# Experts' way down with the weights standing and the activations moving

## The diff under test

Before, 128 tokens of the activations are the standing operand and the 256 output features of the weights move: 7 x 3 matmuls of 256 columns per tile, into sums by token. After, 128 output features of the weights stand and 448 tokens move: 3 x 2 x 2 matmuls per tile, into sums by output feature. The order of the three products puts the one with the activations' low half last, and only that one waits for it. The zeroing of the sums goes, since the first product starts them. At the end of a stage ScalarE and VectorE copy the sums to SBUF, TensorE turns them back in 14 transposes into the banks of gate and up, and VectorE adds them to `x`. One group of semaphores of the ternary feed-forward gets names of its own kind, shared with another stage.

```
@@ experts
-        yp = ps("yp", [128, 4, 2, D])
-
-        zero = sb("zero", [128, 512], F32R)
+        yp = ps("yp", [128, 2, 2, 512])
+        yT = sb("yT", [128, 2, T])
...
+        def back_of(t):
+            return (gp if t < 4 else up)[:, t % 4 // 2, t % 2 * D:(t % 2 + 1) * D]
...
                 def down(m, v):
+                    pe.wait_ge(ahi.sem, ahi.at(m + 1))
                     pe.wait_ge(dlo.sem, dlo.at(m + 1))
-                    pe.wait_ge(alo.sem, alo.at(m + 1))
-                    for t in range(NT):
-                        for k, (act_part, part) in enumerate(((ah, dh), (ah, dl), (al, dh))):
-                            last = nc.tensor.matmul(yp[:, t // 2, t % 2, :], act_part[:, v, t * 128:(t + 1) * 128], part[:, v, :],
-                                                    start=False, stop=is_last(m) and k == 2 and t in (1, 3, 5, NT - 1))
+                    for k, (part, act_part) in enumerate(((dh, ah), (dl, ah), (dh, al))):
+                        if k == 2:
+                            pe.wait_ge(alo.sem, alo.at(m + 1))
+                        for c in range(2):
+                            for n in range(2):
+                                last = nc.tensor.matmul(yp[:, c, n, 0:HN], part[:, v, c * 128:(c + 1) * 128], act_part[:, v, n * HN:(n + 1) * HN],
+                                                        start=early(m, 1) and k == 0, stop=is_last(m) and k == 2)
                     last.then_inc(downed.sem, 1)
+
+                def turn_back(t):
+
+                    pe.wait_ge(kept[0].sem, kept[0].at(1 if (t + 1) * 128 <= HN else 2))
+                    pe.wait_ge(kept[1].sem, kept[1].at(1 if (t + 1) * 128 <= HN else 2))
+                    for c in range(2):
+                        last = nc.tensor.transpose(back_of(t)[:, c * 128:(c + 1) * 128], yT[:, c, t * 128:(t + 1) * 128], K.ident[:, :])
+                    last.then_inc(turned.sem, 1)
...
-                pe.wait_ge(zeroed.sem, zeroed.at(1))
-                for g in range(4):
-                    nc.tensor.matmul(yp[:, g, :, :].rearrange("p t o -> p (t o)"), zero[:, 0:128], zero[:, :], start=True, stop=False)
                 tiles(pe, step)
                 down(NTL - 1, 1)
+                pe.wait_ge(prod.sem, prod.at(NTL))
+                for t in range(NT):
+                    turn_back(t)
... scalar
+                act.wait_ge(downed.sem, downed.at(NTL))
+                for n in range(2):
+                    nc.scalar.copy(yT[:, 0, n * HN:(n + 1) * HN], yp[:, 0, n, 0:HN]).then_inc(kept[0].sem, 1)
... vector
                 dve.wait_ge(downed.sem, downed.at(NTL))
+                for n in range(2):
+                    nc.vector.tensor_copy(yT[:, 1, n * HN:(n + 1) * HN], yp[:, 1, n, 0:HN]).then_inc(kept[1].sem, 1)
                 for t in range(NT):
-                    last = nc.vector.tensor_tensor(K.x[:, t, :], K.x[:, t, :], yp[:, t // 2, t % 2, :], ALU.add)
+                    dve.wait_ge(turned.sem, turned.at(min(t - t % 2 + 2, NT)))
+                    last = nc.vector.tensor_tensor(K.x[:, t, :], K.x[:, t, :], back_of(t), ALU.add)
                 last.then_inc(added.sem, 1)
```

More of the change, by code:

```diff
@@ L1496, in experts @@
         "gated", "upped", "silued", "weighed", "prod", "downed", "added"))
-    zeroed = K.count("ex_zeroed")
+    turned, kept = K.count("ex_turned"), [K.count(f"ex_kept{c}") for c in range(2)]
     guhi, gulo, dhi, dlo, ahi, alo = (K.count(f"ex_{n}") for n in ("guhi", "gulo", "dhi", "dlo", "ahi", "alo"))
@@ L1655, in step @@
                         down_low(m + 1, ahead_k)
-                nc.gpsimd.memset(zero[:, :].bitcast(F32), 0.0).then_inc(zeroed.sem, 1)
                 gate_up_low(0, 0)
@@ L1682, in experts @@
     added.base += 1
-    zeroed.base += 1
+    turned.base += NT
     for u in range(2):
+        kept[u].base += 2
         guld[u].base += NGR // 2 * 64
@@ L2001, in ffn_ternary @@
     chain, xready, xturned, xkept, gated, upped, silued, hready, hturned, hkept, downed, added, scaled, read = (
-        K.count(f"ft_{n}") for n in ("chain", "xready", "xturned", "xkept", "gated", "upped", "silued", "hready", "hturned",
+        K.count(f"ff_{n}") for n in ("chain", "xready", "xturned", "xkept", "gated", "upped", "silued", "hready", "hturned",
                                      "hkept", "downed", "added", "scaled", "read"))
```

## The program it belongs to

```
def _moe(x2d, Wg, Wu, Wd, cw):
    g = jnp.einsum('th,ehi->eti', x2d, Wg)
    u = jnp.einsum('th,ehi->eti', x2d, Wu)
    a = jax.nn.silu(g) * u * cw.T[:, :, None]
    return jnp.einsum('eti,eih->th', a, Wd)
...
x = x + _L0_ffn_ref(_layernorm(x, axis=-1), ...)   # 32 experts of 96 rows, and 16 of 128
...
x = x + _L1_ffn_ref(_layernorm(x, axis=-1), ...)   # 32 experts of 96 rows
```

## The kernel as it stood

| | before |
|---|---|
| median of 3 runs | 2745.4 us |
| the profiled execution: its time, its span | 2752.03 us, 2750.2 us |
| TensorE busy | 2438.1 us (89%) |
| VectorE busy | 1675.3 us (61%) |
| GpSimd busy | 1473.4 us (54%) |
| ScalarE busy | 936.2 us (34%) |
| mean granted TensorE clock | 0.907 |
| way down of stage 0l: 168 matmuls of each kind, median | 283 ns |
| low half of the activations on GpSimd, mean | 2152 ns |

### Profiler output for the unedited kernel

How to read it: one execution, slowest core, us unless ns; L and a number is a source line. 1 busy time by engine, 2 the same in 40 slices (tenths; PEclk the granted TensorE clock), 3 DMA queues, 4 the chain that set the end, 5 groups by cost and what they waited for, 6 DMA issues and landing times. The chain is left out here.

```text
span 2750.2 us, 42515 instructions
## 1 busy us (share of the span) xinstructions
PE 2438.1 (89%) x14855; PEld 1688.5 (61%) x14855; DVE 1675.3 (61%) x2659; ACT 936.2 (34%) x1271; POOL 1473.4 (54%) x857
## 2 busy tenths in 40 slices
PE   5979999995898999999999678878778899999954
PEld 5645555554798987555555567766545755555542
DVE  6856777753232333677775259964576367777547
ACT  2214444441332321344444123312221144444412
POOL 2737888890454540688889124421100079888900
PEclk9979999996899997899999789976889689999977
DMA  7553434410852413344432143200030333444210
GB/s 249 197 138 89 111 89 114 112 34 6 204 135 79 146 43 79 73 96 117 106 90 67 50 118 103 79 10 17 3 105 1 79 85 93 109 114 97 53 46 14
DMA packets 111948, 244.10 MB, mean 89 GB/s; under 512 B 45655, under 2 KB 69191, under 8 KB 110881
## 3 DMA queue, kind: packets, MB, share of 16 engines
q1 hardware_dynamic: 111840, 242.67, 34.3%
HBM read 222.99 MB, written 19.64 MB: 88 GB/s over the span
## 5 line engine op out<-in xcount | busy, mean ns | idle before, releaser
L1057 DVE TENSOR_REDUCE at_mx<-at_pm 112x1 f32<-112x500 f32 x1152 | 722.7, 668 | 264.2 <-PE at_pm L918 261.9
L897 POOL TENSOR_TENSOR at_pp<-at_p 125x896 f32<-125x896 f32 x288 | 631.4, 2193 | 206.9 <-ACT at_p L1040 206.8
L1040 ACT ACTIVATE at_p<-at_sc 125x896 f32<-125x896 f32 x576 | 497.9, 915 | 633.2 <-PE at_sc L952 633.0
L963 PE MATMUL at_cx<-at_p,keys_v 125*64 125x448 f32 x2304 | 495.7, 552 | 0.0
L904 POOL TENSOR_TENSOR at_pp<-at_pp 125x896 f32<-125x896 f32 x192 | 405.8, 2114 | 11.5
L918 PE MATMUL at_pm<-keys_kr,at_qr 64*112 64x500 f32 x1152 | 307.2, 465 | 25.0 <-DVE at_mx L1057 11.3
L918 PEld LDWEIGHTS at_pm<-keys_kr,at_qr 64*112 64x112 f32 x1152 | 147.0, 178 | 232.1 <-DVE at_mx L1057 169.9
L963 PEld LDWEIGHTS at_cx<-at_p,keys_v 125*64 125x64 f32 x2304 | 140.2, 136 | 209.1 <-issue 170.1
L943 PE MATMUL at_sc<-at_qh,keys_kh 64*125 64x448 f32 x1152 | 221.5, 370 | 0.0
L952 PE MATMUL at_sc<-at_shift,at_pick 64*125 64x448 f32 x1152 | 219.7, 367 | 0.0
L947 PE MATMUL at_sc<-at_qh,keys_kl 64*125 64x448 f32 x1152 | 218.9, 366 | 0.0
(11 more groups left out here) (352 smaller groups left out, 4236.4 us busy)
## 6 DMA issues: line engine op xcount, KB each, us to landing
keys_kr<-keys_turned_high SPq DMA_DIRECT2D x96, 375.0 KB, 8.7
keys_kh<-keys_turned_high SPq DMA_DIRECT2D x96, 375.0 KB, 5.1
keys_kl<-keys_turned_low SPq DMA_DIRECT2D x96, 375.0 KB, 7.3
keys_v<-keys_roped SPq DMA_DIRECT2D x48, 375.0 KB
ex0s_cx<-choice SPq DMA_DIRECT2D x16, 448.0 KB, 4.7
keys_turned_high<-fq_th SPq DMA_DIRECT2D x8, 750.0 KB, 3.3
keys_turned_low<-fq_tl SPq DMA_DIRECT2D x8, 750.0 KB, 5.0
ex0l_cx<-choice SPq DMA_DIRECT2D x16, 336.0 KB, 5.2
```

What stands on the lines that cost most here:

```text
L897: nc.gpsimd.tensor_tensor(pp[:, slot, :, :], p[:, 2 * i % SLOTS, :, :], p[:, (2 * i + 1) % SLOTS, :, :], ALU.add).then_inc(paired.sem, 1)
L963: last = nc.tensor.matmul(cx[64 * z:64 * z + 64, 0, 0:W], v[:, u, c, :], p[:, c % SLOTS, z, :], start=c == 0, stop=c == KC - 1)
L1040: nc.scalar.activation(p[:, c % SLOTS, :, :], sc[0:KP, c % 2, :, 0:W], ACT.Exp).then_inc(exped.sem, 1)
L1057: nc.vector.tensor_reduce(mx3[:, u, at:at + 1], pm[0:PW, m % 2, 0:MW], AX.X, ALU.max).then_inc(maxread.sem, 1)
```

## Forecast, written ahead of the run

TensorE was taken to bound the first experts stage, VectorE to be busy for 8.57 of 9 us in the third. Tiles 2.9 us plus ends 3.3 us made 6.2 us less: 2739.3 us, range 2735 to 2743.5.

## Measured

The edit hardly moved the run time (-0.33%).

| | before | after |
|---|---|---|
| median of 12 runs each | 2746.22 us (2740.55 to 2750.7) | 2738.73 us (2730.0 to 2742.66) |
| ratio, 95% interval | | 0.9967 (0.9955 to 0.9979) |
| profiled execution: time, span | 2752.03 us, 2750.2 us | 2730.0 us, 2728.1 us |
| TensorE busy, instructions | 2438.1 us, 14855 | 2410.4 us, 14309 |
| mean granted TensorE clock | 0.907 | 0.92 |

The two medians are 7.5 us apart (a ratio of 0.9973). The ratio of the runs, with its interval, is 5.8 to 12.4 us less, with 9.1 us in the middle.

What follows compares the result with a forecast made beforehand.

Steps and rivals of the forecast that it cites:

- The ends: Ends of the three experts stages: adds start earlier, net 1.1 us per stage, 3.3 us for three.
- the turning back: Stage ends: two copies per engine and the first four transposes with handovers cost about 2.1 us before the adds.
- the forecast's rival: Stage ends: transposes at low clock pace the adds pair by pair, tails' gain lost, about 2743 us; chance of same 0.42.
- The tiles: Some 36 steady tiles of the first two experts stages: 0.08 us less TensorE time each, 2.9 us in all.
- The third stage gains nothing per tile: Third experts stage: no gain per tile, VectorE busy for 8.57 of 9 us and TensorE has slack.
- The dropped zeroing: Zeroing of the sums lies under the first weight loads, so dropping it gives nothing.
- the earlier sums: Last down of a stage: eight turned matmuls run during the low-half wait, four behind; sums ready about 3.3 us earlier.

## Looking back

### Why the prediction was right, and where its terms were off

The forecast was 2739.3 us within 2735 to 2743.5, faster by 6.2 us; measured were 2738.73 us against 2746.22 us and a ratio of 0.9967 (0.9955 to 0.9979). That the median came within 0.6 us of the forecast is luck, since 12 runs of the changed kernel spread from 2730.0 to 2742.66 us. The main cause of the gain is the order of the three products at the end of each experts stage. With the products that need GpSimd's low half of the activations taken last, two thirds of the last down run while that half is made, instead of behind it. In the profiles the adds of the first stage begin 4.37 us after VectorE's last product with this order alone, and 7.46 us after it before. With this order alone, and the matmuls as before, the kernel took 2737.75 us against 2746.02 us (0.9971, 0.9957 to 0.9984). With the turned matmuls but every down waiting for the low half first, as before, it took 2742.62 us (0.9989, 0.9976 to 1.0001).

**The ends were named as the larger part: right.** The prediction had the sums ready 3.3 us earlier and gave 2.1 us back for turning them. Measured in the first stage: the sums were ready 4.35 us after the last product instead of the 7.46 us at which the adds used to begin, so 3.1 us earlier, and turning them back took 1.43 us. That left 1.7 and 1.8 us in the first two stages and 1.0 us in the third, 4.4 us in all, against 1.1 us each and 3.3 us forecast (3.3 less 2.1 would have been 1.2). The term that was mis-sized is the turning back: two copies per engine in 0.97 us on ScalarE and 1.15 us on VectorE, and eight transposes in 0.90 us (879.67 to 880.57), which started behind the first half of the copies. In the first two stages the adds were paced by VectorE, as in the forecast, not by the transposes. In the third the forecast's rival came true in part: it had the transposes run at the low clock and pace the adds. They ran at a mean granted clock of 0.53, and the adds began 0.3 us later behind VectorE's copies and took 2.79 us instead of 2.41 us. It cost 0.7 us at this one end, not the whole gain of the ends. VectorE's own rounding held its copies there for another 0.7 us.

**The tiles: right in sign, too large in size.** Forecast was 0.08 us per tile of the first two stages, measured 0.046 us (7.373 to 7.327). Twelve turned matmuls take 2.47 us (three fours, 873.21 to 875.68), or 0.206 us each instead of the 0.20 us that the prediction took, and the old 21 take 2.51 us (three sevens, 873.85 to 876.36, in the kernel with the order alone). So the term, over the same 36 tiles, is 1.7 us instead of 2.9 us. The forecast took a small difference of two rounded figures (twelve at 0.20 us would be 2.40 us, not its 2.43 us), and a few ns per matmul decide it. Both directions move 5,376 columns per tile, and that is nearly all they cost: nine matmuls and weight loads fewer saved 0.04 us.

On this the Trainium skill, "TensorE: Matmul & The Clock Gate", section "Back-to-back issue gap", gives two figures: a sustained 131 ns for a matmul of 512 columns, and N / 2.4 + 2.5 ns for an isolated one, which for 448 columns is an estimate of 189 ns. The trace agrees with neither: 206 ns for 448 columns is far above the first figure and a little above the second, and the measured 206 ns stands.

**The third stage gains nothing per tile: right.** TensorE's wait for the low half in every tile all but vanished there, from 18.4 us over 24 tiles, 4.9 us of it at the last (tile view of the sums before):

```profile
  POOL ex_al L1653: 18.4, 24
```

to the last down alone, with 0.7 us of a weight load and 0.3 us of the matmul behind it (the same view after; the 7.5 us are one wait for ScalarE's high half at the same down, 3.9 us of the load and 3.5 us of the matmul):

```profile
  ACT ex_ah L1641: 7.5, 2
...
  POOL ex_al L1669: 1.0, 2
```

and yet a tile took 8.773 us before and 8.789 us after, since VectorE, busy for 8.57 of 9 us, sets its length. TensorE's idle time did not go, it moved. Its waits in 160 us of the stage (1640 to 1800: us, times, longest), before:

```profile
PE ex_yp L1578 <- POOL ex_al L1653: 10.6, 18, 0.6
PE ex_up L1590 <- DVE ex_a L1672: 6.4, 18, 0.9
```

and after:

```profile
PE ex_up L1603 <- DVE ex_a L1687: 15.7, 18, 1.5
PE ex_gp L1603 <- POOL ex_wl L1656: 0.4, 2, 0.2
```

What was a wait for GpSimd's low half became a longer wait for VectorE's product: 17.0 us in all before, 16.1 us after.

**The dropped zeroing was put at nothing,** and nothing is seen of it: from the first load to the product of the third tile the three stages took 90.2 and 88.6 us in two kernels that have it, 87.7 and 88.9 us in two that leave it out.

**The sum.** 1.7 + 4.4 = 6.1 us by the trace, against 2.9 + 3.3 = 6.2 us forecast (off 2745.4 us that is 2739.2 us, where the forecast says 2739.3): two misses that cancelled. What the timed ratio shows beyond that (9.1 us, from 5.8 to 12.4) the change does not have to explain: the starts of the stages and the granted clock elsewhere differ by as much between runs of one code, 2735.58 to 2750.63 us in 23 runs of the kernel before.

**What the prediction did not see** is that it was counting two changes. It booked the earlier sums to the turned matmuls ("Turned, eight matmuls (1.6 us) run during that wait"), but fourteen of the old ones do so as well: with the order alone the last down ended as early (adds from 4.37 us, no copies, no transposes), and the three ends came out 9.4 us shorter instead of 4.4 us. Turning the weights round costs 5.0 us at the ends and wins 1.7 us in the tiles. By these traces it takes away from the gain of the order, though the timed medians, 2738.73 and 2737.75 us, are too close to show it.

### What to carry to other kernels

Where a product is summed from parts that come ready at different times, take the late part last and wait only for it; at the end of a stage, where nothing else is left to run, the other products then run while the late part is made. Here a reordered loop made three stage ends 9.4 us shorter in one pair of profiles. Fourteen matmuls of 0.12 us at each end are an estimate of 5.0 us of that; most of the rest hangs on the clock, as the next section tells. When a diff changes a layout and an order together, price each alone, since the layout can be living off the order's gain. A wait that disappears is worth nothing where another engine sets the pace (in the third stage 10.6 us of waits for GpSimd went from 160 us, 9.3 us came back as waits for VectorE, and a tile took 8.773 us before and 8.789 us after).

### What the runs showed that was not expected

The clock after a short idle is not a fixed price. Before, TensorE idled 1.94 us ahead of the last down of the first stage, and its clock then fell to a mean of 0.60 over the 21 matmuls of that down. In the middle of them the starts go from 0.12 us apart to 0.21 us, from the full clock to half of it:

```profile
881.43 0.28 PE L1578 MATMUL ex0l_yp<-ex0l_dh,ex0l_al 128*128 128x256 f32 x1
881.55 0.38 PE L1578 MATMUL ex0l_yp<-ex0l_dh,ex0l_ah 128*128 128x256 f32 x1
881.73 0.41 PE L1578 MATMUL ex0l_yp<-ex0l_dl,ex0l_ah 128*128 128x256 f32 x1
881.94 0.41 PE L1578 MATMUL ex0l_yp<-ex0l_dh,ex0l_al 128*128 128x256 f32 x1
```

With the wait put back in the changed kernel it idled 1.98 us at the same place, and the matmuls behind it ran at 1.00:

```profile
879.50:882.50 3.00, 2.19 (x12) 1.73 (x11) 0.81 (x2) 0.81 (x2) 0.00 (x0) 1.00 0.00 0
```

So what the order gains at a stage end is the time of the matmuls that it moves ahead of the low half, and that time depends on the clock. At full clock it was 1.6 us in the first stage (eight turned matmuls, the changed kernel against the one with the wait put back). With the fall of the clock it was 3.1 us (fourteen old ones, which at 0.12 us would be an estimate of 1.7 us, the kernel before against the one with the order alone). Each is one profile, and how often the clock falls at such an end is not shown.

The Trainium skill, "TensorE: Matmul & The Clock Gate", section "Part 1: The HAM clock gate (the "warmup" mystery)", says that the chip's look at TensorE's activity runs freely and does not start with the kernel, so that the moment of a change of clock varies from run to run. The two ends above fit it, and the 15 us between runs of one code go with mean granted clocks of 0.915 and 0.908; that this is the reason no run here shows.
